# adaLN block on eight cores: half of a modulation chunk direct on TensorE, and the keys' inverse norm as a row

### What does this kernel compute?

```python
mod = (silu(c) @ wmod).reshape(4, 6, 1, 512)
sa, ca, ga, sb, cb, gb = (mod[:, i] for i in range(6))
# ga, gb: sign kept, magnitude at least 0.25
h = layernorm(x) * (1 + ca) + sa            # x: (4, 256, 512)
q, k, v = h @ Wq + bq, h @ Wk + bk, h @ Wv + bv      # inner width 4096
q, k = rms_norm(q, gq), rms_norm(k, gk)     # over all 4096 columns: w * t * rsqrt(mean(t*t) + 1e-6)
# 32 heads of 128
o = softmax(q @ k.T / sqrt(128)) @ v
x = x + ga * (o @ Wo + bo)
h = layernorm(x) * (1 + cb) + sb
x = x + gb * (h @ W.T + bias + lora(h))     # 8 LoRA adapters of rank 16
```

### Which lines change?

`WEIGHED` of chunk 2 goes from four tiles to two: TensorE takes tiles 2 and 3 as columns, between the sums of chunks 1 and 2, and VectorE drops `weigh1(2, 2)` and `weigh1(2, 3)`. The warming matmuls go from 18 to 14, and 5 more follow once x's variance is there. The keys' squares are summed as ones times `acc_k`, which gives the row at once; the root and one Newton step are done on a 128x256 tile, and the diagonal matrices, their products and ScalarE's copy of the row go away. VectorE adds the queries' two half sums in a further instruction, so one product sums them, and `gain_q` of the last pair moves ahead of the inverses.

```diff
-WARM = 18
+WARM, WARM_NORM = 14, 5
-WEIGHED = (0, 2, KT, KT - 1)
+WEIGHED = (0, 2, 2, KT - 1)
...
+        rk_step = early[:, 0:S]
...
# ScalarE
             nc.scalar.activation(table[:, 1:2], ones[:, 0:1], ACT.Sqrt)
+            act.wait_ge(rk_var_ready, 1)
+            nc.scalar.activation(rk[:, :], rk_var[:, :], ACT.Sqrt).then_inc(rk_root, 1)
             act.wait_ge(rms_var, 1)
-            nc.scalar.activation(rms[:, 1], rms[:, 0], ACT.Sqrt).then_inc(rms_root, 1)
+            nc.scalar.activation(rms[:, 1, 0:1], rms[:, 0, 0:1], ACT.Sqrt).then_inc(rms_root, 1)
...
             copy_v(0)
-            act.wait_ge(rk_mm, 1)
-            nc.scalar.activation(rk[:, :], rk_bank[:, 0:S], ACT.Copy).then_inc(rk_ready, 1)
...
# VectorE
             weigh1(2, 0)
             weigh1(2, 1)
             modulation1(1)
-            weigh1(2, 2)
-            weigh1(2, 3)
             split_h(0)
...
             add_last_q(1)
+            dve.wait_ge(q_summed, NG + 1)
+            nc.vector.tensor_tensor(acc_q[:, 0:OWN], acc_q[:, 0:OWN], acc_q[:, OWN:S], ALU.add).then_inc(q_summed, 1)
             lo_wv(3)
 
+            dve.wait_ge(rk_mm, 1)
+            nc.vector.tensor_scalar(rk_var[:, :], rk_bank[:, 0:S], 1.0 / INNER, RMS_EPS, ALU.mult, ALU.add).then_inc(rk_var_ready, 1)
             dve.wait_ge(rms_mm, 1)
-            nc.vector.tensor_scalar(rms[:, 0], rms_bank[:, 0:(TT + 1) * P:P], 1.0 / INNER, RMS_EPS, ALU.mult, ALU.add).then_inc(rms_var, 1)
+            nc.vector.tensor_scalar(rms[:, 0, 0:1], rms_bank[:, 0:1], 1.0 / INNER, RMS_EPS, ALU.mult, ALU.add).then_inc(rms_var, 1)
+            gain_q(PAIRS - 1)
+            dve.wait_ge(rk_var_ready, 1)
+            dve.wait_ge(rk_root, 1)
+            link(nc.vector.reciprocal(rk[:, :], rk[:, :]))
+            link(nc.vector.tensor_tensor(rk_step, rk[:, :], rk[:, :], ALU.mult))
+            link(nc.vector.scalar_tensor_tensor(out=rk_step, in0=rk_step, scalar=-0.5, in1=rk_var[:, :], op0=ALU.mult, op1=ALU.mult))
+            nc.vector.scalar_tensor_tensor(out=rk[:, :], in0=rk_step, scalar=1.5, in1=rk[:, :], op0=ALU.add, op1=ALU.mult).then_inc(rk_ready, 1)
             dve.wait_ge(rms_var, 1)
             dve.wait_ge(rms_root, 1)
-            link(nc.vector.reciprocal(rms[:, 2], rms[:, 1]))
-            link(newton(rms[:, 2], rms[:, 0], rms[:, 3]))
-            for t in range(TT):
-                nc.vector.tensor_scalar(diag[:, t], ident[:], rms[:, 2, t:t + 1], None, ALU.mult).then_inc(diag_ready, 1)
...
-            gain_q(PAIRS - 1)
+            link(nc.vector.reciprocal(rms[:, 2, 0:1], rms[:, 1, 0:1]))
+            link(newton(rms[:, 2, 0:1], rms[:, 0, 0:1], rms[:, 3, 0:1]))
+            for i, factor in enumerate((SOFTMAX_SCALE, -SOFTMAX_SCALE)):
+                nc.vector.tensor_scalar(rms[:, 4, i:i + 1], rms[:, 2, 0:1], factor, None, ALU.mult).then_inc(rms_ready, 1)
             lo_wv(4)
             lo_wv(5)
...
# TensorE
             for i in range(WARM):
+                mm(bank[4][:, 0:P], ones[:], ident[:], start=True, stop=True)
+            pe.wait_ge(var_ready, 1)
+            for i in range(WARM_NORM):
                 mm(bank[4][:, 0:P], ones[:], ident[:], start=True, stop=True)
...
             columns(1, range(WEIGHED[1], KT))
             sum1(1)
+            columns(2, range(WEIGHED[2], KT))
             sum1(2)
...
-            for t in range(TT):
-                sum_squares(t, [acc_k[:, t * P:(t + 1) * P]])
-            pe.wait_ge(q_summed, NG + 1)
-            sum_squares(TT, [acc_q[:, j * OWN:(j + 1) * OWN] for j in range(2)]).then_inc(rms_mm, 1)
+            mm(rk_bank[:, 0:S], ones[:], acc_k[:, 0:S], start=True, stop=True).then_inc(rk_mm, 1)
+            pe.wait_ge(q_summed, NG + 2)
+            mm(rms_bank[:, 0:P], acc_q[:, 0:OWN], ones[:], start=True, stop=True).then_inc(rms_mm, 1)
...
             values_of(0, 1).then_inc(v_mm, 1)
-            for t in range(TT):
-                pe.wait_ge(diag_ready, t + 1)
-                last = mm(rk_bank[:, t * P:(t + 1) * P], ones[:], diag[:, t], start=True, stop=True)
-            last.then_inc(rk_mm, 1)
```

More of the change, by code:

```diff
@@ L114, in adaln_block @@
         norm = sb("norm", [P, 4, TT])
-        rms = sb("rms", [P, 5, TT + 1])
-        diag = sb("diag", [P, TT, P])
+        rms = sb("rms", [P, 5, 2])
+        rk_var = sb("rk_var", [P, S])
         rowmax = sb("rowmax", [P, 2])
@@ L188, in adaln_block @@
         rms_mm, rms_var, rms_root, rms_ready = sem("rms_mm"), sem("rms_var"), sem("rms_root"), sem("rms_ready")
-        diag_ready, rk_mm, rk_ready = sem("diag_ready"), sem("rk_mm"), sem("rk_ready")
+        rk_mm, rk_var_ready, rk_root, rk_ready = sem("rk_mm"), sem("rk_var_ready"), sem("rk_root"), sem("rk_ready")
         wv_hi, wv_lo, v_first_mm, v_mm, v_copied, v_copied_dve = (
@@ L664, in _ @@
             add_last_q(1)
+            dve.wait_ge(q_summed, NG + 1)
+            nc.vector.tensor_tensor(acc_q[:, 0:OWN], acc_q[:, 0:OWN], acc_q[:, OWN:S], ALU.add).then_inc(q_summed, 1)
             lo_wv(3)
+            dve.wait_ge(rk_mm, 1)
+            nc.vector.tensor_scalar(rk_var[:, :], rk_bank[:, 0:S], 1.0 / INNER, RMS_EPS, ALU.mult, ALU.add).then_inc(rk_var_ready, 1)
             dve.wait_ge(rms_mm, 1)
-            nc.vector.tensor_scalar(rms[:, 0], rms_bank[:, 0:(TT + 1) * P:P], 1.0 / INNER, RMS_EPS, ALU.mult, ALU.add).then_inc(rms_var, 1)
+            nc.vector.tensor_scalar(rms[:, 0, 0:1], rms_bank[:, 0:1], 1.0 / INNER, RMS_EPS, ALU.mult, ALU.add).then_inc(rms_var, 1)
[6 more added lines that the diff above has]
+            nc.vector.scalar_tensor_tensor(out=rk[:, :], in0=rk_step, scalar=1.5, in1=rk[:, :], op0=ALU.add, op1=ALU.mult).then_inc(rk_ready, 1)
             dve.wait_ge(rms_var, 1)
             dve.wait_ge(rms_root, 1)
-            link(nc.vector.reciprocal(rms[:, 2], rms[:, 1]))
-            link(newton(rms[:, 2], rms[:, 0], rms[:, 3]))
-            for t in range(TT):
-                nc.vector.tensor_scalar(diag[:, t], ident[:], rms[:, 2, t:t + 1], None, ALU.mult).then_inc(diag_ready, 1)
-            nc.vector.tensor_scalar(rms[:, 4, 0:1], rms[:, 2, TT:TT + 1], SOFTMAX_SCALE, None, ALU.mult).then_inc(rms_ready, 1)
-            nc.vector.tensor_scalar(rms[:, 4, 1:2], rms[:, 2, TT:TT + 1], -SOFTMAX_SCALE, None, ALU.mult).then_inc(rms_ready, 1)
-            gain_q(PAIRS - 1)
+            link(nc.vector.reciprocal(rms[:, 2, 0:1], rms[:, 1, 0:1]))
+            link(newton(rms[:, 2, 0:1], rms[:, 0, 0:1], rms[:, 3, 0:1]))
+            for i, factor in enumerate((SOFTMAX_SCALE, -SOFTMAX_SCALE)):
+                nc.vector.tensor_scalar(rms[:, 4, i:i + 1], rms[:, 2, 0:1], factor, None, ALU.mult).then_inc(rms_ready, 1)
             lo_wv(4)
@@ L859, in sum1 @@
                     mm(mod1_place(i, m), mod1_acc[:, i - 1, m * P:(m + 1) * P], ones[:],
-                       start=WEIGHED[i] == KT, stop=True).then_inc(mod1_done[m], 1)
+                       start=False, stop=True).then_inc(mod1_done[m], 1)
             def queries(n, k):
@@ L1023, in mod2_columns @@
                 mm(gate2_bank[:, :], ones[:], mod_acc[:, L_GB], start=True, stop=True).then_inc(gate2_mm, 1)
[L1025 to L1029, removed]
             pe.wait_ge(q_ready, H - 2)
```

### What does the profiler show before the change?

How to read it: one execution, slowest core, us unless ns; L and a number is a source line. 1 busy time by engine, 2 the same in 40 slices (tenths; PEclk the granted TensorE clock), 3 DMA queues, 4 the chain that set the end, 5 groups by cost and what they waited for, 6 DMA issues and landing times.

```text
span 210.1 us, 4098 instructions; the slowest of 8 cores (208.1 to 210.1 us)
## 1 busy us (share of the span) xinstructions
PE 202.9 (97%) x1336; PEld 182.7 (87%) x1336; DVE 159.0 (76%) x414; ACT 134.3 (64%) x315; POOL 0.9 (0%) x8
## 2 busy tenths in 40 slices
PE   6969999999999999999999999999999999999994
PEld 6858999999999999998888888888888888886964
DVE  1774875667786865998578987898897997886793
ACT  4131645455444455747798989988999889779540
POOL 1000000000000000000000000000000000000000
PEclk9997999999999999999999999999999999999999
DMA  5999598778889999938595779969989723323101
GB/s 111 285 308 308 194 345 253 232 203 271 204 169 221 363 303 271 355 57 286 202 263 171 152 112 369 312 144 317 263 118 250 281 63 90 101 58 111 36 0 50
DMA packets 17444, 43.08 MB, mean 205 GB/s; under 512 B 2192, under 2 KB 2704, under 8 KB 16784
## 3 DMA queue, kind: packets, MB, share of 16 engines
q1 hardware_dynamic: 15408, 36.00, 61.0%
q10 hardware_dynamic: 2016, 6.82, 9.3%
HBM read 42.55 MB, written 0.26 MB: 204 GB/s over the span
## 4 chain that ended last, share of the span: by engine, by line
PE 90%; DMA 4%; DVE 3%; SPq 1%; issue 1%; ACT 0%; DVEq 0%
PE bank L934 21%; PE bank L868 21%; PE bank L863 14%; PE bank L978 9%; PE bank L968 7%; PE bank L950 7%; DMA wv_raw<-wmod_early 4%; PE bank L958 3%; PE bank L887 2%; PE bank L1081 1%; PE bank L984 1%; PE bank L1003 1%; DVE early L557 1%; PE bank L859 1%; PE bank L1075 1%
## 5 line engine op out<-in xcount | busy, mean ns | idle before, releaser
L934 PE MATMUL bank<-w_hi,hcat 128*128 128x512 f32 x128 | 45.3, 435 | 0.1
L868 PE MATMUL bank<-hcat,w_hi 128*128 128x256 f32 x240 | 45.0, 288 | 0.0
L868 PEld LDWEIGHTS bank<-hcat,w_hi 128*128 128x128 f32 x240 | 37.2, 191 | 0.0
L868 PE MATMUL bank<-hcat,w_lo 128*128 128x256 f32 x120 | 33.9, 283 | 0.0
L863 PE MATMUL bank<-h,w_raw 128*128 128x128 f32 x256 | 31.3, 275 | 0.0
L863 PEld LDWEIGHTS bank<-h,w_raw 128*128 128x128 f32 x256 | 30.1, 192 | 0.1
L371 ACT ACTIVATE work<-kT 128x512 f32<-128x512 f32 x15 | 9.5, 632 | 30.3 <-DVE kT L603 30.3
L934 PEld LDWEIGHTS bank<-w_hi,hcat 128*128 128x128 f32 x128 | 23.8, 189 | 4.8 <-issue 0.4
L934 PE MATMUL bank<-w_lo,hcat 128*128 128x512 f32 x64 | 25.3, 395 | 0.0
L611 DVE TENSOR_SCALAR qT<-bank,vec,gain 128x128 f32<-128x128 f32 x32 | 11.7, 406 | 17.3 <-ACT work L364 15.8
L428 ACT ACTIVATE work<-work,negmax,rms 128x256 f32<-128x256 f32 x32 | 19.2, 599 | 5.9 <-DVE negmax L690 5.4
(11 more groups left out here) (145 smaller groups left out, 338.1 us busy)
## 6 DMA issues: line engine op xcount, KB each, us to landing
wv_raw<-wv SPq DMA_DIRECT2D x32, 256.0 KB, 7.0
wo_raw<-wo SPq DMA_DIRECT2D x32, 256.0 KB, 4.1
w_raw<-wk SPq DMA_DIRECT2D x13, 512.0 KB, 5.6
w_raw<-wq ACTq DMA_DIRECT2D x13, 512.0 KB, 7.2
w_raw<-wmod_late SPq DMA_DIRECT2D x4, 1024.0 KB, 7.6
w_raw<-wk SPq DMA_DIRECT2D x6, 256.0 KB, 11.3
w_raw<-wq SPq DMA_DIRECT2D x3, 512.0 KB, 12.3
wv_raw<-wmod_early SPq DMA_DIRECT2D x4, 256.0 KB, 7.8
```

The costliest lines, as they stand in the source:

```text
L868: last = mm(k_place(n), lhs[:, s, n % 2, k, :], hcat[:, k, rhs], start=k == 0 and i == 0, stop=k == KT - 1 and i == 2)
L934: last = mm(v_bank[t][:, :], hcat[:, k, lhs], rhs[:, s], start=k == 0 and i == 0, stop=k == KT - 1 and i == 2)
```

### How fast was the old version?

| What | Value |
|---|---|
| time before, median of 3 | 211.39 us (210.98 to 211.99) |
| the profiled execution's own time | 211.91 us |
| its span on the slowest core, core 7 | 210.1 us |
| spans of cores 0 to 7 | 208.1, 209.3, 208.1, 208.6, 208.2, 209.1, 208.1, 210.1 us |
| granted TensorE clock, core 7 / core 5 / the others | 0.991 / 0.999 / 1.000 |
| busy on core 7: TensorE, VectorE, ScalarE | 202.9, 159.0, 134.3 us (97%, 76%, 64%) |
| the chain that ended last | TensorE 90%, DMA 4%, VectorE 3% |

### What was predicted before the run?

TensorE was taken to bound the kernel at both places changed. The terms -0.9 -0.8 +0.6 gave some -1.1 us, of which 0.7 was kept: 210.7 us, range 209.2 to 211.9.

### Did it help?

The kernel now needs 1.2% more time.

The changed kernel takes 214.14 us (median of 4 runs, 212.73 to 214.44) against 211.51 us before (210.98 to 211.99), a ratio of 1.0119 with an interval of 1.0075 to 1.0163. It is slower by 1.2%, where 210.7 us had been forecast. Times, ratios and counts of cores are of runs in which no core stood near 0.87 of its clock for the whole run, but in the last pair of experiments every run of the kernel before (median 231.42 us) and of the kernel before with less traffic (231.47 us) had such cores, and there only cores at full clock are used.

What follows compares the result with a forecast made beforehand.

Steps and rivals of the forecast that it cites:

- the term of +0.6 us: In the middle: VectorE's wide row delays TensorE's next scores, which spends the 0.7 us saved and adds about 0.6 us.
- maxima(0) some 1.5 us later: In the middle: root and products of the keys' row on 128x256 tiles put maxima(0) some 1.5 us behind its 98.89.
- the slack: In the middle: TensorE's next scores began at 100.25, only 0.9 us behind the end of maxima(0).
- Some 0.9 us earlier on every core: At the start: without two products of VectorE's weighing (1.00 us), the sum for chunk 2 starts some 0.9 us earlier.
- The clock loss at the start: First keys on core 7 took 4.44 us against 2.75 on core 0; that 1.7 us loss goes, half counted: 0.8 us.
- About 0.7 us less TensorE work: In the middle: twelve instructions of square sums and diagonal products, 1.05 and 0.61 us, shrink to four.
- The way to the other side: Wide reciprocal and products take twice the estimate and the low clock stays: middle costs 2 us, kernel 212.3; slower had 0.13.

Runs made afterwards that it cites:

- the last pair of experiments: The kernel before (231.47 us) and the start of the change alone (210.91 us), both with 0.77 MB less of the queries' weights of pairs 1 and 2 loaded.

### Why was the prediction wrong?

The forecast was 210.7 us with a range of 209.2 to 211.9. It had three terms: -0.9 us for the earlier sum of modulation chunk 2, -0.8 for the clock loss behind the idle time at the start, +0.6 for the row of inverse norms in the middle, and kept 0.7 of the 1.1 us. Measured were 214.14 us against 211.51. "The middle" is the stretch of TensorE from the first product of ones and squares, behind the last pair of heads, to the first transpose of the heads' loop.

**The main cause: VectorE's wide reciprocal, in the term of +0.6 us.** The root's inverse on a 128x256 tile takes 1.74 us, where the three products beside it take 0.42 to 0.43 each; before, the inverse was taken on three columns. TensorE waits 1.68 us for the maximum of the first scores (maxima(0)) ahead of its scores of head 2 and then 0.31 us for VectorE's copy of v. The middle grows from 9.54 to 11.42 us, +1.9 and not +0.6. With a multiply and add in the reciprocal's place and nothing else changed, that instruction took 0.28 us, the middle 9.97 us, and the kernel was level with the one before (ratio 0.9996, 0.9967 to 1.0025). The Trainium skill, "VectorE: DVE Perf Modes", section "First, the fixed hardware budget", says that `Reciprocal` runs as iterative-divide operations with a repeat count of 8. The trace agrees in kind: from 0.16 us for one column to 1.74 for 256 it grows by 6.2 ns a column, six times the 1.0 ns of a product of two tensors (0.16 to 0.42 us).

**The two steps of that term that failed.** The first is the estimate "maxima(0) some 1.5 us later": counted from the first product of ones it starts 2.04 us later, 0.5 more. The second is the slack. The forecast set the delay against 0.9 us that TensorE's scores of head 2 had behind maxima(0). But VectorE's copy of v stands behind maxima(0) as well, and before the change it ended only 0.25 us ahead of the TensorE product that waits for it. So nearly the whole delay arrived: 2.04 us of it made the middle 1.88 longer, and with the reciprocal replaced 0.61 made it 0.47 longer (core 0). By these figures the forecast's own 1.5 us would have cost about 1.3, an estimate, and not 0.6. That the copy limits is read from the traces; no run moved the copy by itself.

**A cost that the sum did not have: the clock behind the new wait.** The forecast counted a lowered clock only as a loss that the change would remove. The new wait brings it on: on three cores of eight in the profile TensorE ran about 3.2 us near half speed behind it (0.50 to 0.54 granted), and the middle took 12.9 us there, 1.5 more than on the others. Cores with a mean clock below 0.995 were 9 of 32 in the changed kernel, 14 of 64 with its middle and the start of the kernel before, 1 of 72 when seven products of ones and the identity filled the wait, and none of 48 when the reciprocal was gone. In each of the four runs of the changed kernel the slowest core, whose time counts, was such a core. With the wait filled the kernel took 213.2 us, against 214.14 without; their ratios to the kernel before, 1.0079 (1.0048 to 1.0111) and 1.0119 (1.0075 to 1.0163), overlap, so 0.9 us is an estimate of what the clock costs. The Trainium skill, "TensorE: Matmul & The Clock Gate", section "What's actually happening", puts it so: "the default state is throttled, and activity releases the throttle". The trace agrees in that the 0.50 of the clock comes behind idle time, though on some cores only.

**"Some 0.9 us earlier on every core" fell.** The idle time at chunk 2 does go, and with the start of the change alone the keys of the second pair of heads began at 19.4 to 20.6 us where it had been 19.8 to 22.5. But six of eight cores then waited up to 1.13 us at the fourth pair, whose weights had not landed, and the middle was reached at a median of 92.1 us, as before. With 0.77 MB less to move ahead of those weights no core waited there. How much such waits take back stays open: they came with the start of the kernel before too (up to 1.69 us, in the kernel with the new middle alone), and in the run with less traffic the earlier keys did not occur (20.0 to 21.5 us). The sum looked only at the first wait of TensorE and not at what feeds it 10 us later.

**The clock loss at the start did go in the changed kernel's profile, and was worth little.** None of its cores ran its first keys slowly. In the three kernels that have the new start and no long wait in the middle (the start alone, the reciprocal replaced, the wait filled) 2 of 184 cores were below 0.995, against 10 of 192 of the kernel before beside them. But only a third of the runs before (8 of 24) had such a core, and the start alone came to 0.9972 (0.9935 to 1.0009), not clear of no change.

**"About 0.7 us less TensorE work" held**: 5.71 us instead of 6.37 up to the scores of head 2, counted where the wait was filled. That this would be spent in waiting held as well. The way to the other side that the forecast named was the right one in kind: the wide reciprocal and products costing the middle 2 us. They cost it 1.9, and on cores whose clock fell 3.4. Its other condition, that the low clock at the start stays, is not what happened: the low clock came in the middle, and the time went beyond its 212.3 us.

### What carries over to other kernels?

When a narrow column of statistics is turned into a wide row to save TensorE a product, cost each VectorE operation on the wide tile by its own kind, the division above all: here 0.66 us saved on TensorE bought 2.04 us of delay on VectorE's in-order list. Look at the slack of every consumer behind that list and not only of the first: the first had 0.9 us, the second 0.25, and 1.88 us of the delay arrived. Count a new wait of TensorE twice, once for itself and once for the clock of what follows. A start made earlier is worth only what the next transfers allow: read when the weights of the following steps land before counting it.

### What did the runs show of the hardware that was not expected?

A RECIPROCAL of 128x256 f32 on VectorE takes 1.74 us and a TENSOR_SCALAR of the same tile 0.28 us. A wait of TensorE of 1.68 us followed by one of 0.31 was enough for the half clock on some cores and not on others with the same program (3 of 8 in one profile, 2 of 8 in another), and so was a wait of 1.77 us elsewhere (from 32.6 us on, behind a wait that ended at 31.23), while a wait of 1.69 us at the same place on another core, in the kernel with the new middle alone, was followed by a granted clock of 1.00. Seven products of ones and the identity in the wait ahead of the scores of head 2 kept the clock there on all eight cores profiled.
